# Four graph layers on Trainium2: the end after the GRU with Prelu on ScalarE, centred attention vectors, the last residual and bias through matmuls with diag(degree), and new orders

## The chip, the cores and the metric

The kernel runs on the 8 cores of one Trainium2 chip, each with two of the 16 graphs. A core has TensorE (PE in the profile), VectorE (DVE), ScalarE (ACT), GpSimd (POOL) and SyncE (SP). The metric is the device time in microseconds (us) of the slowest core; lower is better.

## The reference

Each graph has 512 nodes of 128 features and a dense weighted adjacency `adj`. Four layers follow one another, each in a residual with a layer norm:

```python
x = _layernorm(x + _L0_gnn_ref(x, adj, L0_gnn_kernel), axis=-1)       # relu(D adj' D x K)
x = _layernorm(x + _L1_gnn_ref(x, adj, nodemask, ...), axis=-1)       # gated graph network, 4 GRU layers
x = _layernorm(x + _L2_gnn_ref(x, adj, W_pre, a_snd, a_rec), axis=-1) # attention
x = _layernorm(x + _L3_gnn_ref(x, adj, weight, bias), axis=-1)        # normalised aggregation
```

The change touches what follows the GRU, and these parts of the reference are what it computes:

```python
# L2: h = x W_pre; e_s = h a_snd; e_r = h a_rec
logits = leaky_relu(e_s[:, :, None] + e_r[:, None, :], 0.2)
logits = where(adj + I > 0, logits, -1e9)
att = softmax(logits, axis=1);  out = einsum('bsr,bru->bsu', att, h)
# L3: d_inv = (sum(adj) + 1e-6) ** -0.5
z = (d_inv * adj * d_inv) @ x @ weight + bias
```

## The kernel before

The work is laid out by hand, engine by engine: every engine has its own block with its instructions in written order and waits on semaphores between them. No scheduler moves anything. A core holds both its graphs, X and Y, in SBUF as four row tiles (`t`) of 128 nodes; two tiles make a half (`h`). The two graphs take turns, so that one graph's vector work lies beside the other's matmuls.

The GRU runs as eight steps (`step(q)`, four layers by X and Y, from about 42 to 104 us). TensorE's products there are done in three parts of the faster fp32r type (`in_parts`: high x high, low x high, high x low).

After it, for each graph:

- `post_back` turns the state back to rows, `post_res` adds x1 and takes the moments (VectorE), `inverse_std` is GpSimd's power, `norm_state` makes the normed x2 on GpSimd.
- The attention vectors are `wa = W_pre a`. The state times `wa` (`last_times_wa`, 2 columns) gives `ecol`, to which VectorE adds the part of x1 (`sum_times_wa`) and minus the mean times `wa`'s sums (`centred_times_wa`), then scales it (`attention_terms`). `att_bcast` spreads the sender's column over a bank by four fp32 matmuls with the identity.
- `att_max` (VectorE) adds the mask and takes each row's maximum, `att_logits` (ScalarE, Identity with a bias) adds the other term, `att_lrelu` (VectorE) is the leaky maximum in place, `att_exp` (ScalarE) the exponential with its sum, `att_inverse` the reciprocal, `att_weight` (GpSimd) scales x2's rows by it into `xs`.
- `att_agg` is eight fp32 products of 256 columns (four tiles by two halves), `agg_copy` brings each half to SBUF, `att_lin` multiplies by `wpre` onto the residual that `att_lin_start` put into the bank. `keep_warm` is ten matmuls whose results are not used, between `att_lin_start(X)` and `att_bcast(Y)`.
- `att_moments`, `inverse_std`, `att_norm` give the normed input of the last layer, divided by the root of the degree (`xs`). A second scale, `rstd_inv`, and `att_shift` give ScalarE's `x3s`, the residual times the root of the degree, to which GpSimd adds the scaled bias (`add_bias`).
- `l3_agg(X)` is eight fp32 products again. For Y it is `l3_agg_in_parts`: `at_hi`/`at_lo` are split during the GRU (`split_at`, ScalarE at steps 5 and 6, GpSimd after the last `split_hT`), `xs_hi`/`xs_lo` after the norm, and 24 fp32r products of 256 columns follow (line 489).
- `l3_lin` multiplies by `w3`. X's residual is added by VectorE (`l3_res`), Y's by a matmul with the identity (`residual`). Then moments, power, and the last scale and shift, on ScalarE for three halves and on VectorE for Y's second.

TensorE's written order at the end is:

```python
            att_agg(X)
            att_lin_start(Y)
            att_lin(X)
            att_agg(Y)
            att_lin(Y)
            l3_agg(X)
            l3_agg_in_parts(0)
            l3_lin(X)
            l3_agg_in_parts(1)
            l3_lin(Y)
```

## Time and profile before

| what | us |
|---|---|
| time before, median of 2 runs | 140.14 (139.98 to 140.3) |
| the profiled execution's own time | 140.16 |
| its span, the slowest of 8 cores (core 2) | 138.4 (the cores: 135.1 to 138.4) |
| busy on that core: PE / DVE / ACT / POOL | 115.2 / 101.6 / 80.2 / 68.5 |

The profile is of one execution. The span runs from the first to the last instruction of a core; the time also has what lies around it, 1.76 us here. Durations of matmuls are modelled and overlap, so the pace of a row of matmuls is read from start to start. An fp32 matmul stands as two instructions, a transpose or an fp32r one as one. A buffer appears under the name of the tile that it shares: `hn_hi_x` and `hn_lo_x` are `xs_hi` and `xs_lo` at the end, and `a_lo_x` is `at_lo`. The end on core 2, in order: the last step's matmuls to 100.6 us, X's attention from 102.7 us, Y's from 112.6 us, the last layer from 124.2 us, the store to 138.4 us.

### The profile page before, as it was taken

The numbers are of one execution on the slowest core, as the hardware profiler recorded it, in microseconds if no ns is written. First come the engines' busy times: TensorE is split into PE (matmuls) and PEld (weight loads), VectorE is DVE, ScalarE is ACT, GpSimd is POOL, SyncE is SP. The second block draws the span as 40 slices with busy tenths as digits, with TensorE's granted clock in tenths as the row PEclk, the third lists the DMA queues.
The fourth block names the chain that finished last, engine by engine and source line by source line (L and its number), as shares of the span: only waits on it lengthen the run. The fifth ranks groups of instructions, "written<-read, shape, count | busy, mean of one in ns | idle before, by whom it ended". The sixth has DMA issues, their size and how long they took to land.

```text
span 138.4 us, 1846 instructions; the slowest of 8 cores (135.1 to 138.4 us)
## 1 busy us (share of the span) xinstructions
PE 115.2 (83%) x554; PEld 94.6 (68%) x554; DVE 101.6 (73%) x290; ACT 80.2 (58%) x167; POOL 68.5 (49%) x86
## 2 busy tenths in 40 slices
...
DMA packets 3753, 5.43 MB, mean 39 GB/s; under 512 B 928, under 2 KB 2080, under 8 KB 3744
## 3 DMA queue, kind: packets, MB, share of 16 engines
...
q8 instruction: 4, 0.07, 0.2%
...
## 4 chain that ended last, share of the span: by engine, by line
PE 56%; DVE 16%; POOL 8%; DMA 7%; issue 5%; ACT 3%; SPq 2%; POOLq 1%; DVEq 0%
DMA a_raw_y<-in_adj 7%; PE b_u L357 5%; PE b_u L359 5%; PE b_u L358 5%; PE b_agg L307 3%; PE b_r L359 3%; PE b_r L358 3%; PE b_r L357 3%; DVE rg L892 2%; PE b_z L357 2%; PE b_z L358 2%; PE b_t L351 2%; PE b_z L359 2%; POOL rstd_y L1189 2%; POOL x_y L1217 2%
## 5 line engine op out<-in xcount | busy, mean ns | idle before, releaser
L1243 POOL TENSOR_TENSOR hT_lo_y<-hT_y,hT_hi_y 128x512 fp32r<-128x512 f32 x4 | 5.7, 1422 | 14.5 <-ACT hT_hi_y L595 12.6
L1189 POOL TENSOR_TENSOR rstd_y<-ve_y,exps 128x2 f32<-128x2 f32 x8 | 6.6, 830 | 8.4 <-DVE ve_y L780 6.5
L892 DVE SCALAR_TENSOR_TENSOR rg<-rg,hb 128x512 f32<-128x512 f32 x8 | 8.6, 1074 | 2.7 <-ACT rg L654 2.7
L1243 POOL TENSOR_TENSOR hT_lo_x<-hT_x,hT_hi_x 128x512 fp32r<-128x512 f32 x4 | 5.2, 1294 | 10.5 <-ACT hT_hi_x L595 7.9
L654 ACT ACTIVATE rg<-b_r,half_b 128x512 f32<-128x512 f32 x8 | 5.5, 688 | 8.3 <-PE b_r L359 8.3
L641 ACT ACTIVATE uT_hi<-b_u 128x512 fp32r<-128x512 f32 x8 | 4.8, 595 | 9.5 <-PE b_u L359 9.5
L881 DVE TENSOR_TENSOR uT_lo<-b_u,uT_hi 128x512 fp32r<-128x512 f32 x8 | 5.5, 688 | 5.0 <-ACT uT_hi L641 5.0
L1235 POOL TENSOR_TENSOR wh_lo<-whht,wh_hi 128x384 fp32r<-128x384 f32 x4 | 4.7, 1170 | 8.5 <-ACT wh_hi L570 8.5
L1189 POOL TENSOR_TENSOR rstd_x<-ve_x,exps 128x2 f32<-128x2 f32 x8 | 6.1, 763 | 5.0 <-DVE ve_x L780 5.0
L659 ACT ACTIVATE zg<-b_z,half_b 128x512 f32<-128x512 f32 x8 | 5.5, 688 | 4.7 <-PE b_z L359 4.7
L664 ACT ACTIVATE ng<-rg,bih 128x512 f32<-128x512 f32 x8 | 5.8, 724 | 3.8 <-DVE rg L897 3.8
L357 PE MATMUL b_u<-a_hi_y,hn_hi_y 128*128 128x512 f32 x16 | 7.1, 442 | 0.8 <-ACT hn_hi_y L584 0.8
L357 PE MATMUL b_u<-a_hi_x,hn_hi_x 128*128 128x512 f32 x16 | 6.7, 420 | 0.9 <-ACT agg_y L578 0.9
L908 DVE SCALAR_TENSOR_TENSOR ng<-zg,ng 128x512 f32<-128x512 f32 x8 | 6.3, 790 | 1.1 <-ACT ng L664 1.0
L359 PE MATMUL b_u<-a_hi_y,hn_lo_y 128*128 128x512 f32 x16 | 6.8, 422 | 0.0
L358 PE MATMUL b_u<-a_lo_y,hn_hi_y 128*128 128x512 f32 x16 | 6.7, 421 | 0.0
L804 DVE CUSTOM_DVE_ANT_0 picked<-a_raw_x,ident 128x128 f32<-128x128 f32 x4 | 1.2, 292 | 7.5 <-DMA a_raw_x<-in_adj 7.5
L359 PE MATMUL b_u<-a_hi_x,hn_lo_x 128*128 128x512 f32 x16 | 6.3, 392 | 0.0
L358 PE MATMUL b_u<-a_lo_x,hn_hi_x 128*128 128x512 f32 x16 | 6.3, 391 | 0.0
L1230 POOL TENSOR_TENSOR a_lo_x<-at_y,at_hi 128x512 fp32r<-128x512 f32 x4 | 5.6, 1410 | 1.0 <-ACT at_hi L672 1.0
L897 DVE TENSOR_TENSOR rg<-b_xn,rg 128x512 f32<-128x512 f32 x8 | 5.5, 690 | 0.2
L650 ACT ACTIVATE hb<-b_hn,bhh 128x512 f32<-128x512 f32 x8 | 5.5, 682 | 0.2
...
## 6 DMA issues: line engine op xcount, KB each, us to landing
...
```

What stands on the lines that cost most here:

```text
L357: nc.tensor.matmul(bank[:], w_hi, m_hi, start=start, stop=False)
L358: nc.tensor.matmul(bank[:], w_hi, m_lo, start=False, stop=False)
L359: return nc.tensor.matmul(bank[:], w_lo, m_hi, start=False, stop=stop)
L650: nc.scalar.activation(hb[:], b_hn[:], ACT.Identity, bias=bhh[:, layer, 2:3], scale=0.5)
L654: nc.scalar.activation(rg[:], b_r[:], ACT.Tanh, bias=half_b[:, layer, 0:1], scale=0.25)\
L659: nc.scalar.activation(zg[:], b_z[:], ACT.Tanh, bias=half_b[:, layer, 1:2], scale=0.25)\
L664: nc.scalar.activation(ng[:], rg[:], ACT.Tanh, bias=bih[:, layer, 2:3], scale=0.5)\
L892: m = tick(nc.vector.scalar_tensor_tensor(rg[:], rg[:], 1.0, hb[:], ALU.add, ALU.mult))
L908: w = tick(nc.vector.scalar_tensor_tensor(ng[:], zg[:], 1.0, ng[:], ALU.subtract, ALU.mult))
L1189: nc.gpsimd.tensor_tensor(rstd[s][:, ts], ve[s][:, ts], exps[:, NT:NT + HT], ALU.pow)\
L1230: nc.gpsimd.tensor_tensor(at_lo[:, t, :], at[Y][:, t, :], at_hi[:, t, :].bitcast(F32), ALU.subtract).then_inc(at_lo_ready, 1)
L1243: nc.gpsimd.tensor_tensor(hT_lo[s][:], hT[s][:], hT_hi[s][:].bitcast(F32), ALU.subtract)\
```

## The change

Everything before the last GRU layers stays, but for a constant matrix and the vectors made from it.

- *Prelu.* `att_logits` uses ScalarE's Prelu with slope 0.2 in place of Identity; VectorE's `att_lrelu` is gone. ScalarE does logits and exponentials of a half together for X, and in pairs for Y.
- *Centred vectors.* GpSimd makes `centre = I - 1/128` once; the matmul that made `wa`'s sums now makes `wa_c = centre @ wa`, and the states are multiplied by `wa_c`. `centred_times_wa` is gone.
- *Broadcast.* `att_bcast` is four transposes instead of four fp32 matmuls.
- *Last residual and bias.* `diag3` holds diag(degree) in four tiles a graph, made by ScalarE in steps 5 and 6 at the places of `split_at`. `l3_lin_start` puts the bias by a matmul with the identity, and degree times `xs` by two matmuls with `diag3` a half, into the bank. `x3s`, `rstd_inv`, `att_shift`, `add_bias`, `l3_res` are gone; ScalarE's `l3_norm` reads the banks.
- *Y's last aggregation* is fp32, as X's: 8 products for 24. Both `split_at` and `split_xs3` are gone.
- *Orders* of all four engines after the GRU.

```diff
             def att_bcast(s):
                 pe.wait_ge(ecol_ready[s], 1)
                 for t in range(NT):
-                    last = nc.tensor.matmul(es_bank[s][:, cols(t)], ecol[s][:, 0, t:t + 1].to_broadcast([P, P]),
-                                            ident[:], start=True, stop=True)
+                    last = nc.tensor.transpose(es_bank[s][:, cols(t)], ecol[s][:, 0, t:t + 1].to_broadcast([P, P]),
+                                               ident[:])
...
+            def l3_agg(s, th):
+                aggregate("l3", s, half(th), xs[s], at[s], lambda t: (xs3_ready[s], t // HT + 1))
+
+            def l3_lin_start(s, h):
+
+                pe.wait_ge(xs3_ready[s], h + 1)
+                if h == 0:
+                    pe.wait_ge(bias3s_ready[s], 1)
+                    pe.wait_ge(diag3_ready[s], NT)
+                residual(lin_banks["l3"][s][h], bias3s[s], h)
+                for t in half(h):
+                    nc.tensor.matmul(lin_banks["l3"][s][h][:, cols(t)], diag3[s][:, t, :], xs[s][:, t, :],
+                                     start=False, stop=False)
...
-            att_agg(X)
+            att_agg(X, range(NT))
+            att_lin(X)
             att_lin_start(Y)
-            att_lin(X)
-            att_agg(Y)
+            att_agg(Y, half(0))
+            l3_agg(X, 0)
+            l3_lin_start(X, 0)
+            att_agg(Y, half(1))
+            l3_agg(X, 1)
+            l3_lin_start(X, 1)
             att_lin(Y)
-            l3_agg(X)
-            l3_agg_in_parts(0)
             l3_lin(X)
-            l3_agg_in_parts(1)
+            l3_agg(Y, 0)
+            l3_lin_start(Y, 0)
+            l3_agg(Y, 1)
+            l3_lin_start(Y, 1)
             l3_lin(Y)
...
             def att_logits(s, t):

                 act.wait_ge(umax_ready[s], t + 1)
-                nc.scalar.activation(att[s][:, t, :], att[s][:, t, :], ACT.Identity, bias=ecol[s][:, 1, t:t + 1])\
+                nc.scalar.activation(att[s][:, t, :], att[s][:, t, :], ACT.Prelu, bias=ecol[s][:, 1, t:t + 1], alpha=SLOPE)\
                     .then_inc(logit_ready[s], 1)
...
-            step(5, after_u=[lambda: split_at(0)], last=[lambda: split_at(1)])
-            step(6, after_u=[lambda: split_at(2)], last=[lambda: split_at(3)])
...
+            step(5, after_u=[lambda: degree_diagonal(X, 0), lambda: degree_diagonal(X, 1)],
+                 last=[lambda: degree_diagonal(X, 2), lambda: degree_diagonal(X, 3)])
+            step(6, after_u=[lambda: degree_diagonal(Y, 0), lambda: degree_diagonal(Y, 1)],
+                 last=[lambda: degree_diagonal(Y, 2), lambda: degree_diagonal(Y, 3)])
...
             pool.wait_ge(consts_ready, 4)
+            nc.gpsimd.tensor_scalar(centre[:], ident[:], 1.0, -1.0 / C, ALU.mult, ALU.add).then_inc(consts_ready, 1)
...
-            for t in range(NT):
-                split_at(t)
             inverse_std("gru", X, 0)
             inverse_std("gru", X, 1)
             norm_state(X, 0)
             norm_state(X, 1)
+            att_weight(X, 0)
+            att_weight(X, 1)
             inverse_std("gru", Y, 0)
+            inverse_std("gru", Y, 1)
+            att_weight(X, 2)
+            att_weight(X, 3)
             norm_state(Y, 0)
```

On TensorE, at the start of Y's attention aggregation, stood (`b_r`, `b_xn` are Y's banks, `b_agg`, `b_lin` X's, `att` the weights, `at` the transposed adjacency, `xs` the scaled rows):

```order
L307 MATMUL b_r<-att_y,xs_y 128x256
L307 MATMUL b_xn<-att_y,xs_y 128x256
L322 MATMUL b_z<-wpre,agg_y 128x128 x2
L322 MATMUL b_hn<-wpre,agg_y 128x128 x2
L307 MATMUL b_agg<-at_x,xs_x 128x256 x2
L307 MATMUL b_lin<-at_x,xs_x 128x256 x2
L307 MATMUL b_agg<-at_x,xs_x 128x256 x2
L307 MATMUL b_lin<-at_x,xs_x 128x256 x2
L489 MATMUL b_r<-at_hi,hn_hi_x 128x256
L489 MATMUL b_r<-a_lo_x,hn_hi_x 128x256
```

and now stands:

```order
L301 MATMUL b_r<-att_y,xs_y 128x256
L301 MATMUL b_xn<-att_y,xs_y 128x256
L301 MATMUL b_r<-att_y,xs_y 128x256
L301 MATMUL b_xn<-att_y,xs_y 128x256
L301 MATMUL b_agg<-at_x,xs_x 128x256 x2
L301 MATMUL b_lin<-at_x,xs_x 128x256 x2
L308 MATMUL b_t<-bias3s_x,ident 128x256
L485 MATMUL b_t<-xs_x,diag_x 128x128 x2
L301 MATMUL b_r<-att_y,xs_y 128x256
L301 MATMUL b_xn<-att_y,xs_y 128x256
L301 MATMUL b_r<-att_y,xs_y 128x256
L301 MATMUL b_xn<-att_y,xs_y 128x256
```

Y's attention products are now cut in two halves, with half of X's last aggregation, X's bias and two diagonal matmuls after the first.

On ScalarE, from the first logits on, stood (L682 logits, L689 exponentials, L578 copies):

```order
L682 ACTIVATE att_x<-att_x,ecol_x 128x512 x4
L689 ACTIVATE att_x,den_x<-att_x,nmx_x 128x512 x4
L682 ACTIVATE att_y<-att_y,ecol_y 128x512 x4
L578 ACTIVATE agg_x<-b_agg 128x256
L689 ACTIVATE att_y,den_y<-att_y,nmx_y 128x512
L578 ACTIVATE agg_x<-b_lin 128x256
L689 ACTIVATE att_y,den_y<-att_y,nmx_y 128x512 x3
L578 ACTIVATE agg_y<-b_r 128x256
L578 ACTIVATE agg_y<-b_xn 128x256
```

and now stands (L659 Prelu logits, L666 exponentials, L559 copies):

```order
L659 ACTIVATE att_x<-att_x,ecol_x 128x512 x2
L666 ACTIVATE att_x,den_x<-att_x,nmx_x 128x512 x2
L659 ACTIVATE att_x<-att_x,ecol_x 128x512 x2
L666 ACTIVATE att_x,den_x<-att_x,nmx_x 128x512 x2
L659 ACTIVATE att_y<-att_y,ecol_y 128x512
L559 ACTIVATE agg_x<-b_agg 128x256
L659 ACTIVATE att_y<-att_y,ecol_y 128x512
L559 ACTIVATE agg_x<-b_lin 128x256
L666 ACTIVATE att_y,den_y<-att_y,nmx_y 128x512 x2
L659 ACTIVATE att_y<-att_y,ecol_y 128x512 x2
L666 ACTIVATE att_y,den_y<-att_y,nmx_y 128x512 x2
L559 ACTIVATE agg_y<-b_r 128x256
```

X's logits and exponentials alternate by halves, and only one of Y's logits now stands ahead of X's first copy and one ahead of the second, where all four stood ahead of both.

On GpSimd, from Y's state norm on, stood (L1189 powers, L1217 state norm, L1196 attention weights, L1210 the second scale):

```order
L1189 TENSOR_TENSOR rstd_y<-ve_y,exps 128x2
L1217 TENSOR_SCALAR x_y<-y_y,moments_y,rstd_y 128x128 x2
L1189 TENSOR_TENSOR rstd_y<-ve_y,exps 128x2
L1196 TENSOR_TENSOR xs_x<-x_x,rden_x 128x128 x4
L1217 TENSOR_SCALAR x_y<-y_y,moments_y,rstd_y 128x128 x2
L1196 TENSOR_TENSOR xs_y<-x_y,rden_y 128x128 x4
L1189 TENSOR_TENSOR rstd_x<-ve_x,exps 128x2 x2
L1210 TENSOR_TENSOR rstd_inv_x<-ve_inv_x,exps 128x2 x2
L1189 TENSOR_TENSOR rstd_y<-ve_y,exps 128x2 x2
```

and now stands, from X's state norm on (L1100 powers, L1114 state norm, L1107 attention weights):

```order
L1114 TENSOR_SCALAR x_x<-y_x,moments_x,rstd_x 128x128 x4
L1107 TENSOR_TENSOR xs_x<-x_x,rden_x 128x128 x2
L1100 TENSOR_TENSOR rstd_y<-ve_y,exps 128x2 x2
L1107 TENSOR_TENSOR xs_x<-x_x,rden_x 128x128 x2
L1114 TENSOR_SCALAR x_y<-y_y,moments_y,rstd_y 128x128 x4
L1100 TENSOR_TENSOR rstd_x<-ve_x,exps 128x2 x2
L1107 TENSOR_TENSOR xs_y<-x_y,rden_y 128x128 x4
L1100 TENSOR_TENSOR rstd_y<-ve_y,exps 128x2 x2
```

The two powers of X after its attention (`rstd_x`, the second pair) now stand ahead of Y's four weights `xs_y`, where they stood behind them.

## Rows read from the trace of the kernel before

**Rows 1.** The cores: core, span, mean granted TensorE clock

```profile
core 2: 138.4 us, clock 0.935
```

**Rows 2.** Timeline of GpSimd (POOL), core 2: start, us, instruction [idle before <-releaser]

```profile
89.24 4.25 POOL L1230 TENSOR_TENSOR a_lo_x<-at_y,at_hi 128x512 fp32r<-128x512 f32 x3
94.48 1.31 POOL L1230 TENSOR_TENSOR a_lo_x<-at_y,at_hi 128x512 fp32r<-128x512 f32 x1 [0.99 <-ACT at_hi L672]
```

**Rows 3.** Timeline of VectorE (DVE), core 2, in the last X step and after

```profile
90.76 1.57 DVE L892 SCALAR_TENSOR_TENSOR rg<-rg,hb 128x512 f32<-128x512 f32 x1 [0.53 <-ACT rg L654]
...
94.68 1.66 DVE L913 SCALAR_TENSOR_TENSOR hT_x<-qz,ng 128x512 f32<-128x512 f32 x1
...
102.03 0.41 DVE L952 SCALAR_TENSOR_TENSOR ecol_x<-moments_x,minus_wsum,ecol_x 128x4 f32<-128x4 f32 x2
...
104.35 0.69 DVE L966 CUSTOM_DVE_ANT_0 att_x<-att_x,b_t 128x512 f32<-128x512 f32 x1 [0.24 <-PE b_t L459]
...
108.25 0.69 DVE L987 SCALAR_TENSOR_TENSOR att_x<-att_x 128x512 f32<-128x512 f32 x1
...
119.23 0.48 DVE L772 BATCH_NORM_STATS2 stats_x<-b_t 128x6 f32<-128x128 f32 x2
...
119.96 0.16 DVE L1001 SCALAR_TENSOR_TENSOR ve_x<-moments_x,deg_x 128x2 f32<-128x2 f32 x1
...
121.98 0.73 DVE L793 TENSOR_SCALAR xs_x<-b_t,moments_x,rstd_x 128x128 f32<-128x128 f32 x2 [0.39 <-POOL rstd_x L1189]
```

**Rows 4.** Timeline of TensorE (PE), core 2, from the last step on

```profile
96.40 0.44 PE L449 MATMUL b_agg<-ident,hT_x 128*128 128x128 f32 x2 [0.84 <-DVE hT_x L913]
...
102.70 1.61 PE L459 MATMUL b_t<-ident,ecol_x 128*128 128x128 f32 x8 [2.06 <-DVE ecol_x L960]
...
107.02 1.19 PE L314 MATMUL b_t<-x_x,ident 128*128 128x256 f32 x2 [0.24 <-DVE mx_x L966]
...
108.50 3.40 PE L429 MATMUL b_hn<-hT_hi_y,wh_hi 128*128 128x512 f32 x10
112.58 1.16 PE L459 MATMUL b_z<-ident,ecol_y 128*128 128x128 f32 x8 [0.67 <-DVE ecol_y L960]
113.73 0.70 PE L307 MATMUL b_agg<-att_x,xs_x 128*128 128x256 f32 x2
...
119.47 0.70 PE L307 MATMUL b_r<-att_y,xs_y 128*128 128x256 f32 x2 [0.27 <-POOL xs_y L1196]
```

**Rows 5.** Windows, core 2: stretch, length, busy by engine (xinstructions), PEclk, DMA

```profile
119.40:133.70 14.30, 14.16 (x84) 12.22 (x84) 11.50 (x59) 7.55 (x22) 11.11 (x18) 1.00 0.00 1
103.30:110.00 6.70, 6.46 (x24) 5.72 (x24) 6.42 (x24) 3.46 (x7) 3.08 (x4) 0.50 0.00 0
```

**Rows 6.** Timeline of ScalarE (ACT), core 2, in the attention

```profile
105.08 2.56 ACT L682 ACTIVATE att_x<-att_x,ecol_x 128x512 f32<-128x512 f32 x4 [2.88 <-DVE mx_x L966]
...
113.16 0.72 ACT L689 ACTIVATE att_x<-att_x,nmx_x 128x512 f32<-128x512 f32 x1 [0.64 <-DVE att_x L987]
...
117.06 0.38 ACT L578 ACTIVATE agg_x<-b_agg 128x256 f32<-128x256 f32 x1
```

**Rows 7.** Timeline of GpSimd (POOL), core 2, in the attention and at the end

```profile
114.62 0.40 POOL L1196 TENSOR_TENSOR xs_x<-x_x,rden_x 128x128 f32<-128x128 f32 x1 [0.23 <-DVE rden_x L993]
...
133.84 0.70 POOL L1189 TENSOR_TENSOR rstd_y<-ve_y,exps 128x2 f32<-128x2 f32 x1 [0.41 <-DVE ve_y L1048]
```

**Rows 8.** Chain that ended last, core 2: start us, us, what

```profile
123.95 0.45 PE b_hn L322 x4
124.39 0.86 PE b_agg L307 x4
```

**Rows 9.** Windows, core 2, of the instructions of line 489 alone

```profile
127.86:129.36 1.50, 1.50 (x12) 1.46 (x12) 1.00 0.00 0
```

**Rows 10.** Windows, core 6

```profile
100.60:103.90 3.30, 3.30 (x16) 3.30 (x16) 2.56 (x7) 0.51 (x1) 2.01 (x3) 0.50 0.00 0
```

**Rows 11.** Groups of instructions, ScalarE: busy, mean ns of one, idle before

```profile
L557 ACT ACT_TABLE_LOAD x1 | 1.3, 1283 | 0.8 <-PEq L1339 0.8
```

More of the change, by code:

```diff
@@ L75, in gnn_kernel @@
         avec = sb("avec", [P, 2])
+        centre = sb("centre", [P, P])
         wa = sb("wa", [P, 2])
-        minus_wsum = sb("minus_wsum", [P, 2])
+        wa_c = sb("wa_c", [P, 2])
         bias3 = sb("bias3", [P, C])
@@ L276, in attention_vectors, with centred_vectors @@
                 nc.tensor.matmul(b_z[:, 0:2], wpret[:], avec[:], start=True, stop=True).then_inc(wa_done, 1)
-            def wa_sums():
+            def centred_vectors():
                 pe.wait_ge(wa_ready, 1)
-                nc.tensor.matmul(b_z[:, 2:4], ones[:], wa[:], start=True, stop=True).then_inc(wa_done, 1)
+                pe.wait_ge(consts_ready, 5)
+                nc.tensor.matmul(b_z[:, 2:4], centre[:], wa[:], start=True, stop=True).then_inc(wa_done, 1)
             def times_wa(bank, s):
                 for t in range(NT):
-                    last = nc.tensor.matmul(bank[:, 2 * t:2 * t + 2], hT[s][:, cols(t)], wa[:], start=True, stop=True)
+                    last = nc.tensor.matmul(bank[:, 2 * t:2 * t + 2], hT[s][:, cols(t)], wa_c[:], start=True, stop=True)
                 return last
@@ L478, in att_lin @@
                     linear("att", s, h, wpre, False)
[L480 to L504 removed]
+            def l3_agg(s, th):
[9 more added lines that the diff above has]
+                                     start=False, stop=False)
             def l3_lin(s):
                 for h in HALVES:
[L508 to L515 removed]
+                    linear("l3", s, h, w3, False)
             turn_adj(X, range(NT))
@@ L621, in first_times_wa, with l3_norm, degree_diagonal @@
                                      scale=0.5).then_inc(x1wa_ready, 1)
-            def normalise(kind, s, h, scale, dst, ready, src=None):
-                act.wait_ge(shift_ready[kind][s], h + 1)
+            def l3_norm(s, h):
+                act.wait_ge(shift_ready[s], h + 1)
                 for t in half(h):
-                    summed = lin_banks[kind][s][h][:, cols(t)] if src is None else src[:, t, :]
-                    last = nc.scalar.activation(dst[s][:, t, :], summed, ACT.Identity,
-                                                bias=shift[s][:, t:t + 1], scale=scale[s][:, t:t + 1])
-                last.then_inc(ready[s], 1)
+                    last = nc.scalar.activation(xo[s][:, t, :], lin_banks["l3"][s][h][:, cols(t)], ACT.Identity,
+                                                bias=shift[s][:, t:t + 1], scale=rstd[s][:, t:t + 1])
+                last.then_inc(out_ready[s], 1)
+            def degree_diagonal(s, t):
+                if t == 0:
+                    act.wait_ge(deg3_ready[s], 1)
+                nc.scalar.activation(diag3[s][:, t, :], ident[:], ACT.Copy, scale=deg3[s][:, t:t + 1])\
+                    .then_inc(diag3_ready[s], 1)
             def restore_diagonal(s):
@@ L818, in degrees @@
                     m.then_inc(deg3_ready[s], 1)
-            def inverse_deg3(s):
-                dve.wait_ge(deg3_ready[s], 1)
-                nc.vector.reciprocal(inv_deg3[s][:], deg3[s][:])
             def at_copy(s, t):
```

241 lines of the change are left out of this document (59 added, 182 removed).

## The prediction

> **What bounds the kernel now.** Read first the cores: core 2 is the slowest, with a span of 138.4 us [rows 1]. The profiled execution took 140.16 us, so 1.76 us lie around the span; the median shown is 140.14 us, so I add straight to 140.16. All times below are core 2's. The change leaves all but the end alone, so read next, in order of time, the four compute engines from 90 us on. Three places set the end.
>
> *The last X step.* GpSimd splits `at_y` from 89.24 to 93.5 us and at 94.48 us [rows 2]. VectorE's `rg` takes 1.57 us there and `hT_x` 1.66, where a SCALAR_TENSOR_TENSOR of that shape otherwise takes 0.69 [rows 3]. TensorE waits 0.84 us for that `hT_x` [rows 4].
>
> *The way into the attention.* TensorE is all but idle from 100.6 to 102.7 us, waiting for `ecol_x`, and has a granted clock of 0.50 (1.2 GHz) from 103.3 to 110.0 us [rows 4, 5]. It broadcasts Y's vector at 112.58 us and starts X's attention aggregation at 113.73 us [rows 4]. ScalarE starts X's last exponential only at 113.16 us, since each waits for VectorE's leaky maximum [rows 3, 6].
>
> *The end.* From its start on Y's attention aggregation, 119.47 us, to 133.68 us TensorE hardly stops: 14.16 us busy of 14.30 at full clock (1.00, 2.4 GHz) [rows 4, 5]. Its order there is full: Y's 8 products, Y's linear, X's 8, Y's 24 in parts, the two last linears. So each matmul added here costs its own length, and each saved on VectorE, ScalarE or GpSimd costs or gives nothing unless TensorE comes to wait.
>
> **The change, part by part.**
>
> 1. *GpSimd's `split_at` goes* (4 of some 1.4 us) [rows 2]. `rg` returns to 0.69 us, so ScalarE's `ng` and with it `hT_x` come 0.9 us sooner, and `hT_x` itself is about 1 us shorter: it ends near 94.4 us, before TensorE is done with the matmuls ahead of it (95.40 us). The first transpose starts at 95.40 instead of 96.40 us: **-1.0 us**, and all the rest of that step is paced by TensorE. Bounds: 0 (if ScalarE's new `degree_diagonal` took the place) to -1.0. I take -1.0: the diagonals are 8 small activations, each at most the 0.62 us of a 512-wide one [rows 6], two in the place of one, where ScalarE otherwise waits for TensorE. GpSimd's other work in that stretch is unchanged, so no new operation stands against VectorE there.
>
> 2. *Centred vectors.* Two VectorE operations on `ecol_x` go, 0.45 us from 102.03 to 102.48 [rows 3], and they sit on TensorE's wait: **-0.45 us**. The X broadcast as four transposes ends before VectorE is done with `hT_y` anyway. VectorE's first X maximum, at 104.35 us before, comes at 102.8: `ng` may start at 101.2 and `hT_y` ends at 102.77. The new matrix `centre` is one GpSimd operation in the 3 us before the first adjacency rows land: nothing.
>
> 3. *Prelu.* The 8 VectorE operations of 0.69 us go, and ScalarE's activation stays one of four in 2.56 us, 0.62 from start to start [rows 3, 6]. X's maxima are there at 103.5, 104.1, 105.0 and 105.6 us; ScalarE then runs four Prelus of 0.62 and four exponentials of 0.72 nearly without a wait, and starts the last one at 108.2 instead of 113.16. `ecol_y` is ready at 109.7. But TensorE comes to it behind two residual matmuls (1.48 us cold, from start to start in [rows 4]) that wait for the fourth X maximum, and ten `keep_warm` matmuls. Until 110.1 us the clock stays at the lower level, if its low stretch lies where it did: residuals to 107.1, seven matmuls of 0.43 us to 110.1, three of 0.22 us to 110.8. So Y's broadcast moves from 112.58 to 110.8 us, **-1.8 us** in all, and its four transposes take about 0.6 us for 1.15: X's aggregation starts at 111.4 us for 113.73.
>
> 4. *The order up to Y's first product.* X's eight products end as before, 3.3 and 3.7 us after their start, so at 114.7 and 115.1. ScalarE then has, in this order, copy (0.28), Prelu of Y (0.62), copy (0.38): the second copy lands at 116.0. X's linear half takes 0.61 us to its end (116.6). VectorE: one reciprocal first, then statistics, aggregates and `ve_x`, 0.89 us [rows 3], 117.8. GpSimd: `rstd_x` 0.70 us [rows 7], to 118.5. Only then, by the new GpSimd order, `att_weight(Y, 0)`, 0.40 us [rows 7]: TensorE starts Y at 119.0 instead of 119.47. Of the 2.3 us won, **0.5 us** are left; Y's weights used to stand ahead of X's `inverse_std`, now they stand behind it. ScalarE is the other reason: its queue waits idle about 1.9 us for the first copy ahead of `att_logits(Y, 1)`, so the last `den_y` comes at 120.2 us, hardly sooner.
>
> 5. *TensorE from there.* One product of 256 columns in fp32 is 0.43 us (x4 in 0.86 us are two of them, as each is two instructions), one linear matmul of 128 columns 0.22 (x4 in 0.45), one product in parts 0.12 (12 in 1.50) [rows 8, 9]. Before: 14.2 us. After, in its order: half of Y's attention products 1.73, half of X's last 1.73, bias residual 0.43 and two diagonals 0.44, the same four again, together 8.66; Y's linear 0.87; X's 0.87: **10.4 us**. Here TensorE must wait for Y's normalisation: Y's linear is done in halves 9.3 and 9.7 us after the start, and statistics 0.89, `rstd_y` 0.70, `xs_y` 0.73 [rows 3, 7] and the steps between put its first product at 11.8. That is a **1.35 us** wait that X's aggregation used to cover. Then 4 products 1.73, bias and diagonals 0.87, again 1.73 and 0.87, the last linear 0.87 and 0.17 to its end: **6.3 us**. Sum 18.1 for 14.2, **+3.9 us**: diagonals and X's bias +2.6, fp32 for the parts +0.5 (8 x 0.43 for 24 x 0.12), the wait and small gaps +0.8.
>
> 6. *After the last matmul* the chain is the one of before: statistics [rows 3], `rstd_y`, `xo_y`, the store. The two halves of the last linear now end 0.43 us apart where it was 0.95, and VectorE needs 0.81 us a half, so the second waits: **+0.35 us**. `l3_res` (0.42 us a half) goes for X, but X's output is not last.
>
> Sum: -0.5 + 3.9 + 0.35 = **+3.75 us**, span 142.1, time **143.9 us**.
>
> What is not in the rows: a matmul with `diag3`. Bounds: 0.12 us (a product in parts) and 0.43 us (one of 256 columns); 4 a graph, so -0.8 to +1.7 us on the sum. I take 0.22, the linear matmul of the same shape and type. Prelu: between the 0.62 us of the activation in its place and that plus the 0.69 of the operation that it replaces; one of the eight stands on the chain (item 4), so 0 to +0.7 us. I take 0, the activation's row. A table load for Prelu: D below.
>
> **The rivals.**
>
> *A. TensorE grows cold at the end (145.3 us).* Between Y's residuals (117.3 us) and 119.0 TensorE has nothing, and 0.5 us of gaps before that. Before the low stretch of [rows 5] it was idle for 2.1 us. If this new gap brings one low stretch as long as core 6's from 100.6 to 103.9 [rows 10], fp32 products take 1.48/0.87 = 1.7 times as long over 3.4 us: +1.4 us. Against it: the busy rest around the gap. With eight cores and the slowest counting, one is enough.
>
> *B. The wait of 1.35 us or the cold front shrinks (142.0).* If no low stretch comes at 103 us, since the idle time is 1.6 us instead of 2.1, `keep_warm` ends before `ecol_y` is there and everything from Y's broadcast is 1.0 us earlier: 142.9. If Y's normalisation overlaps better too, up to 0.9 less. For it: core 6's low stretch was only half as long as core 2's [rows 5, 10].
>
> *C. Not slower (138.4).* The lead of 2.3 us at X's aggregation reaches the end, because TensorE's additions lie in waits. It decides whether TensorE waits over 3 us after 119 us for something other than its own queue. Before, it did for 0.27 us [rows 4], and the new waits are for the results of its own matmuls. 140.16 - 2.3 + 0.5 for the wider last halves and one unhidden product = 138.4.
>
> *D. Table loads (150 or more).* Exp and Prelu now alternate on ScalarE eight times. One table load takes 1283 ns [rows 11]. If Prelu needed its own table, five loads stood ahead of X's second copy and three after it: 6.4 to 10.3 us. Against it: the built program has one load, at its start, as before. The Trainium skill (ScalarE: Activation LUTs, Table sets: the hidden batching unit) says to batch calls by set since every switch costs a load and a drain, about 2.7 us; by its figure the estimate would be 13 to 21 us. The order of the program speaks against any switch.
>
> **How the numbers follow.** The forecast 0.60, A 0.18, B 0.13, C 0.07, D 0.02. The forecast's own range is 143.0 to 144.8 (a diagonal matmul between 0.17 and 0.3 us, starts of Y off by 0.5 us). The range of 8 in 10 is cut at 141.4 (some of B and C left out) and 146.2 (A with two cores' phases, a dearer Prelu or diagonal). Faster or slower by 2%, about what a measurement of this kernel can tell from no change, is under 137.3 or over 142.9. Slower: nearly all of the forecast's 0.60, minus 0.07 for its low end, 0.18, 0.02, and 0.02 of B: 0.75. Faster: part of C: 0.03. Within: 0.22.
>
> **What would show it.** Right: no VectorE operation of 1.5 us near 91 us and no wait ahead of the first `b_agg` transpose; Y's broadcast behind the last `keep_warm` matmul without a wait, near 110.8; Y's attention products starting near 119.0 on a wait for GpSimd's `xs_y`; a TensorE wait of over 1 us for VectorE's `xs_y` near 130; the last linear ending near 137. Wrong: Y's products starting before 117.5; diagonal matmuls under 0.15 us; no wait near 130; a second table load; a granted clock of 0.50 after 117 us (then A); the last linear before 135.

## The result and the profile after

The changed kernel takes 143.4 us (median) against 139.79 us for the kernel before in the same runs: a ratio of 1.0242, with a 95% interval of 1.0194 to 1.029. The ratio leaves out the executions in which the cores of one die ran longer at a lower granted clock, as one of 156.38 us, so it is not the quotient of the two medians. The kernel is slower, by some 3.4 us; that it is so by 2% or more is not settled, as the interval begins just under that. The forecast was 143.9 us with a range of 141.4 to 146.2.

The profiled execution took 143.15 us, its slowest core, core 7, 141.4. Rows of before are core 2's, rows of after core 7's, so only distances between rows are compared. The slowest core:

```profile
core 7: 141.4 us, clock 0.938
```

TensorE's timeline, core 7, answers to [rows 4]: start, us, instruction, and in brackets the idle time ahead with what ended it.

```profile
93.88 0.38 PE L443 MATMUL b_agg<-ident,hT_x 128*128 128x128 f32 x2
...
99.68 0.96 PE L453 MATMUL b_t<-ident,ecol_x 128*128 128x128 f32 x4 [1.61 <-DVE ecol_x L923]
...
105.72 4.69 PE L423 MATMUL b_hn<-hT_hi_y,wh_hi 128*128 128x512 f32 x10
110.24 0.60 PE L453 MATMUL b_z<-ident,ecol_y 128*128 128x128 f32 x4
110.68 0.60 PE L301 MATMUL b_agg<-att_x,xs_x 128*128 128x256 f32 x2
...
118.08 0.70 PE L301 MATMUL b_r<-att_y,xs_y 128*128 128x256 f32 x2 [1.28 <-POOL xs_y L1107]
...
122.07 0.61 PE L485 MATMUL b_t<-xs_x,diag_x 128*128 128x128 f32 x4
122.51 0.60 PE L301 MATMUL b_r<-att_y,xs_y 128*128 128x256 f32 x2
...
130.07 1.13 PE L301 MATMUL b_r<-at_y,xs_y 128*128 128x256 f32 x4 [1.27 <-DVE xs_y L769]
...
135.82 0.61 PE L316 MATMUL b_hn<-w,agg_y 128*128 128x128 f32 x4
```

No wait stands ahead of the first `b_agg` transpose. Y's broadcast follows the ten `keep_warm` matmuls without a wait. Y's first attention product waits 1.28 us for GpSimd, and Y's last aggregation 1.27 us for VectorE. Four diagonal instructions take 0.44 us (122.07 to 122.51).

VectorE's timeline, same core, for [rows 3]:

```profile
89.25 0.69 DVE L864 SCALAR_TENSOR_TENSOR rg<-rg,hb 128x512 f32<-128x512 f32 x1 [0.47 <-ACT rg L641]
...
92.19 0.69 DVE L885 SCALAR_TENSOR_TENSOR hT_x<-qz,ng 128x512 f32<-128x512 f32 x1
...
108.17 0.29 DVE L923 TENSOR_TENSOR ecol_y<-ecol_y,rstd_y 128x8 f32<-128x8 f32 x1 [0.51 <-POOL rstd_y L1100]
...
110.88 0.69 DVE L929 CUSTOM_DVE_ANT_0 att_y<-att_y,b_z 128x512 f32<-128x512 f32 x1 [2.35 <-PE b_z L453]
```

`rg` and `hT_x` are back to 0.69 us from 1.57 and 1.66. `ecol_y` is ready at 108.46, but its broadcast starts at 110.24: it is TensorE that is late, and VectorE then waits 2.35 us for it.

ScalarE and GpSimd between X's and Y's products ([rows 6, 7] before):

```profile
101.91 1.34 ACT L659 ACTIVATE att_x<-att_x,ecol_x 128x512 f32<-128x512 f32 x2 [2.28 <-DVE mx_x L929]
...
113.90 0.39 ACT L559 ACTIVATE agg_x<-b_agg 128x256 f32<-128x256 f32 x1 [1.57 <-PE b_agg L301]
114.19 0.71 ACT L659 ACTIVATE att_y<-att_y,ecol_y 128x512 f32<-128x512 f32 x1
```

```profile
116.08 0.72 POOL L1100 TENSOR_TENSOR rstd_x<-ve_x,exps 128x2 f32<-128x2 f32 x1 [3.97 <-DVE ve_x L959]
116.96 0.70 POOL L1100 TENSOR_TENSOR rstd_x<-ve_x,exps 128x2 f32<-128x2 f32 x1 [0.16 <-DVE ve_x L959]
117.63 0.76 POOL L1107 TENSOR_TENSOR xs_y<-x_y,rden_y 128x128 f32<-128x128 f32 x2
```

Two Prelus take 1.34 us. Y's weights `xs_y` stand behind both of X's `rstd_x`, as the new order has it. The windows of core 7 (stretch, length, busy by engine, PEclk) answer to [rows 5]:

```profile
118.00:136.50 18.50, 17.08 (x96) 15.26 (x96) 6.29 (x33) 5.05 (x14) 3.96 (x8) 1.00 0.04 14
...
107.25:110.00 2.75, 2.75 (x8) 2.07 (x8) 0.73 (x6) 0.06 (x1) 2.58 (x6) 0.50 0.02 6
```

From Y's first attention product to the last matmul the granted clock is the full one, 2.4 GHz, on all cores; `keep_warm`, all of it on this core, runs at 1.2 GHz. ScalarE's groups still have one table load:

```profile
L538 ACT ACT_TABLE_LOAD x1 | 1.3, 1283 | 0.8 <-PEq L1221 0.8
```

**Stages of every kernel.** Each figure is the median over the eight cores of a distance between two starts in the timelines of the one profiled execution. P1 is VectorE's first `hn_lo` to its third (`step(0)` and into `step(1)`); P2 its sixth `hn_lo` to the first `b_agg` transpose; B from there to X's first attention product; C to Y's; D to the end of the last matmul; E to the span's end. What lies between P1 and P2 takes the same in all by the median, 24.3 us. "Sum" is the difference of all six from before; "timed" is the measured ratio's distance from 1, times 140 us.

| kernel | P1 | P2 | B | C | D | E | sum | timed |
|---|---|---|---|---|---|---|---|---|
| before | 22.19 | 21.93 | 17.26 | 5.74 | 14.21 | 4.65 | | |
| after | 21.57 | 20.91 | 16.35 | 7.40 | 18.35 | 4.97 | +3.6 | +3.4 |
| e1_no_diag | 21.56 | 20.91 | 16.50 | 7.40 | 15.92 | 5.04 | +1.3 | +1.1 |
| e2_cover | 21.56 | 20.91 | 16.46 | 7.40 | 17.13 | 5.03 | +2.5 | +1.9 |
| e3_gpsimd_split | 21.57 | 22.04 | 15.87 | 7.40 | 18.36 | 5.02 | +4.3 | +3.8 |
| e4_weights_first | 21.56 | 20.91 | 16.48 | 5.96 | 18.51 | 4.98 | +2.4 | +1.9 |
| k1_warm5 | 21.57 | 20.91 | 15.42 | 7.40 | 18.35 | 4.98 | +2.6 | +3.5 |
| f1_orders | 21.48 | 20.91 | 16.14 | 5.96 | 17.29 | 4.99 | +0.8 | +0.9 |
| f2_no_diagonals | 22.37 | 20.93 | 16.20 | 6.05 | 15.29 | 4.61 | -0.5 | 0.0 |
| b1_fp32_alone | 22.77 | 20.92 | 17.35 | 5.75 | 14.48 | 4.69 | 0.0 | -0.6 |
| b2_prelu_alone | 22.38 | 21.92 | 16.23 | 5.39 | 14.26 | 4.70 | -1.1 | -1.6 |
| g1_prelu_fp32 | 22.39 | 20.93 | 16.54 | 5.38 | 14.54 | 4.61 | -1.6 | -1.5 |
| g2_three_parts | 22.39 | 20.93 | 15.98 | 5.39 | 14.53 | 4.62 | -2.1 | -2.9 |
| g3_warm5 | 22.81 | 20.93 | 15.31 | 5.39 | 14.54 | 4.62 | -2.4 | -2.6 |

The six stages account for the measured difference within 0.6 us in all kernels but two (g2_three_parts, 0.8, and k1_warm5, 0.9). What lies ahead of the first `hn_lo` is in no stage and differs from core to core, 24.3 to 29.0 us. D, C, P2 and E are alike on nearly all cores of a kernel, P1 and B are not, so small differences in those two count for little. Where the change lost is D, +4.1, and C, +1.7; what it won is P2, -1.0, B, -0.9, and P1, -0.6, which nobody had meant.

### The profile page after: what moved, and what is told of

It is laid out like the page before. It is cut to its first block, busy times and chain, and to the rows that moved or that the text cites. A ratio compares the mean times of both kernels' runs of the same rounds, so it can differ in the third digit from the quotient of the medians.

```text
span 141.4 us, 1799 instructions; the slowest of 8 cores (138.7 to 141.4 us)
## 1 busy us (share of the span) xinstructions
PE 119.3 (84%) x558; PEld 98.3 (69%) x558; DVE 93.2 (66%) x264; ACT 76.6 (54%) x161; POOL 55.0 (39%) x75
## 4 chain that ended last, share of the span: by engine, by line
PE 65%; DVE 15%; DMA 7%; issue 3%; SPq 3%; ACT 2%; POOL 2%; POOLq 1%; DVEq 0%
DMA a_raw_y<-in_adj 7%; PE b_u L351 6%; PE b_u L353 6%; PE b_u L352 6%; PE b_hn L423 3%; PE b_r L301 3%; PE b_r L353 3%; PE b_r L352 3%; PE b_r L351 3%; PE b_z L352 3%; PE b_z L351 2%; PE b_agg L301 2%; PE b_lin L301 2%; PE b_z L353 2%; PE b_xn L301 2%
## 5 line engine op out<-in xcount | busy, mean ns | idle before, releaser
L1100 POOL TENSOR_TENSOR rstd_x<-ve_x,exps 128x2 f32<-128x2 f32 x8 | 6.1, 762 | 17.3 <-DVE ve_x L756 11.4
L1100 POOL TENSOR_TENSOR rstd_y<-ve_y,exps 128x2 f32<-128x2 f32 x8 | 5.7, 716 | 15.6 <-DVE ve_y L959 8.6
L1133 POOL TENSOR_TENSOR hT_lo_y<-hT_y,hT_hi_y 128x512 fp32r<-128x512 f32 x4 | 5.1, 1284 | 13.4 <-ACT hT_hi_y L576 12.7
L864 DVE SCALAR_TENSOR_TENSOR rg<-rg,hb 128x512 f32<-128x512 f32 x8 | 6.6, 823 | 2.5 <-ACT rg L641 2.5
L748 DVE BATCH_NORM_STATS2 stats_y<-b_z 128x6 f32<-128x128 f32 x4 | 1.0, 289 | 10.7 <-PE b_z L316 10.7
L352 PE MATMUL b_u<-a_lo_y,hn_hi_y 128*128 128x512 f32 x16 | 7.2, 450 | 0.0
```

What stands on the lines that cost most here:

```text
L352: nc.tensor.matmul(bank[:], w_hi, m_lo, start=False, stop=False)
L864: m = tick(nc.vector.scalar_tensor_tensor(rg[:], rg[:], 1.0, hb[:], ALU.add, ALU.mult))
L1100: nc.gpsimd.tensor_tensor(rstd[s][:, ts], ve[s][:, ts], exps[:, NT:NT + HT], ALU.pow)\
L1133: nc.gpsimd.tensor_tensor(hT_lo[s][:], hT[s][:], hT_hi[s][:].bitcast(F32), ALU.subtract)\
```

## The experiments

The theory: the loss is what TensorE does from Y's first product on (diagonals, the bias, a wait that the new order leaves uncovered), and the order on GpSimd eats most of what Prelu wins ahead of it. The rivals: the time goes to the clock, or Prelu and the missing splits win nothing in the first place.

**1. e1_no_diag: the changed kernel without `diag3` and bias.** It leaves out the last residual and the bias of both graphs.

```diff
-            l3_lin_start(X, 0)
...
-                    linear("l3", s, h, w3, False)
+                    linear("l3", s, h, w3, True)
```

> The changed kernel without l3_lin_start: neither the bias nor the residual of the last layer is computed, and the last linear starts its bank itself. Theory (TensorE paces the end, each matmul costs its length): the 4 bias matmuls (0.43 us) and 8 diagonal ones (0.22) go, 3.5 us in all, of which the last Y half's copy wait gives back about 0.3; from Y's first attention product to the last matmul 15.2 us instead of 18.35; time -3.2 us. Rival (they lie in TensorE's waits for the normalisation): the wait near Y's last aggregation grows by what X's part loses, and the stretch stays above 16.6 us, time -1.7 us.

Ratio 1.0078 (1.0042 to 1.0113). D is 15.92 us, between the 15.2 of the theory and the 16.6 of its rival: it falls by 2.4 us, not by the whole 3.5 us of the instructions left out (8 of bias at 0.22 us, 16 of diagonals at 0.11). TensorE, core 7:

```profile
127.46 1.13 PE L301 MATMUL b_r<-at_y,xs_y 128*128 128x256 f32 x4 [1.27 <-DVE xs_y L765]
...
132.00 0.71 PE L316 MATMUL b_z<-w,agg_y 128*128 128x128 f32 x4 [0.81 <-ACT agg_y L555]
```

The wait for `xs_y` stays at 1.27 us, and a new one of 0.81 appears for ScalarE's copy, which Y's diagonals had covered. So the diagonals and the bias cost 2.4 us and hide 0.8 to 1.1.

**2. e2_cover: Y's attention whole, ahead of X's last aggregation.**

```diff
-            att_agg(Y, half(0))
+            att_agg(Y, range(NT))
+            att_lin(Y)
             l3_agg(X, 0)
             l3_lin_start(X, 0)
-            att_agg(Y, half(1))
             l3_agg(X, 1)
             l3_lin_start(X, 1)
-            att_lin(Y)
```

> The changed kernel with TensorE's order changed alone: all of Y's attention products, Y's linear, and then all of X's last aggregation, as in the kernel before. Theory (the wait of 1.27 us for xs_y comes from the order that halves Y's attention): no wait longer than 0.2 us before Y's last aggregation, a new one of 0.3 us for the copies of agg_y; the stretch from Y's first product to the last matmul 17.2 us instead of 18.35, time -1.1 us. Rival (the wait is VectorE's and GpSimd's own length): it stays, 18.3 us.

Ratio 1.0139 (1.0051 to 1.0226); D falls by 1.22 us. The same products, with another neighbour, and no wait ahead of Y's aggregation (TensorE, core 7):

```profile
127.22 0.61 PE L316 MATMUL b_u<-w,agg_x 128*128 128x128 f32 x4
127.67 1.03 PE L301 MATMUL b_r<-at_y,xs_y 128*128 128x256 f32 x4
```

The wait of 1.27 us is the order's, as said. D shows it; the time alone does not, as the interval reaches into that of the changed kernel.

**3. e3_gpsimd_split: four GpSimd subtractions put back where `split_at` stood,** on other data; nothing reads the result.

```diff
+            for t in range(NT):
+                pool.wait_ge(u_done, STEPS - 1)
+                nc.gpsimd.tensor_tensor(at_spare[:, t, :], a_raw[Y][:, t, :], a_raw[X][:, t, :], ALU.subtract)
```

> The changed kernel with four GpSimd subtractions of 128x512, two SBUF inputs, put back where split_at stood (their result is used by nobody). Theory (they hold VectorE up): rg of the last X step 1.5 us instead of 0.69, hT_x over 1.2 us, TensorE waits 0.8 us ahead of the first b_agg transpose, time +0.9 us. Rival (it was ScalarE's at_hi in that stretch that made the wait): rg stays at 0.69, no wait, time +0.

GpSimd, VectorE and TensorE of core 1:

```profile
89.00 5.96 POOL L1164 TENSOR_TENSOR at_spare<-a_raw_y,a_raw_x 128x512 f32<-128x512 f32 x4
```

```profile
90.52 1.58 DVE L865 SCALAR_TENSOR_TENSOR rg<-rg,hb 128x512 f32<-128x512 f32 x1 [0.48 <-ACT rg L642]
...
93.73 1.78 DVE L881 SCALAR_TENSOR_TENSOR ng<-zg,ng 128x512 f32<-128x512 f32 x1
95.55 0.69 DVE L886 SCALAR_TENSOR_TENSOR hT_x<-qz,ng 128x512 f32<-128x512 f32 x1
```

```profile
96.30 0.44 PE L444 MATMUL b_agg<-ident,hT_x 128*128 128x128 f32 x2 [0.98 <-DVE hT_x L886]
```

The wait of 0.98 us is back on every core, and P2 with it (22.04). It is enough that GpSimd works there; here `ng` is held up and not `hT_x`, since the four subtractions end at 94.96. The ratio, 1.0274 (1.0205 to 1.0344), lies above the changed kernel's but its interval holds that too: 0.9 us were expected, and the two ratios differ by 0.45 us. B shows where the rest went, 15.87 us for 16.35. The low clock ends 14.1 us after the first transpose here (median), as with the wait in the kernel before (13.8), and 15.3 us after it in the changed kernel; counted from VectorE's sixth `hn_lo` it ends at 36.2 us in both. So without the wait the transposes come 1.1 us sooner but the full clock does not, `keep_warm` takes longer (4.0 us from its start to Y's broadcast for 3.6), and B gives part of the gain back.

**4. e4_weights_first: GpSimd's `att_weight(Y, 0)` ahead of X's `inverse_std`.**

```diff
+            att_weight(Y, 0)
             inverse_std("att", X, 0)
+            att_weight(Y, 1)
             inverse_std("att", X, 1)
-            for t in range(NT):
-                att_weight(Y, t)
```

> The changed kernel with GpSimd's order changed alone: att_weight(Y, 0) ahead of X's first inverse_std after the attention, att_weight(Y, 1) ahead of the second. Theory (the order keeps Y's first product waiting, 1.28 us): TensorE starts Y directly behind Y's residual matmuls, from the first b_agg transpose to Y's first attention product 22.3 us instead of 23.65, the rest unchanged at 18.35, time -1.4 us. Rival (Y's reciprocals or X's normalisation are late next): the start comes sooner, but the wait returns ahead of X's half or of Y's second half, and the stretch grows to 19.5, time -0.3 us.

Ratio 1.0138 (1.0073 to 1.0202). GpSimd and TensorE, core 7:

```profile
114.46 0.40 POOL L1107 TENSOR_TENSOR xs_y<-x_y,rden_y 128x128 f32<-128x128 f32 x1 [3.41 <-DVE rden_y L951]
114.81 0.72 POOL L1100 TENSOR_TENSOR rstd_x<-ve_x,exps 128x2 f32<-128x2 f32 x1
```

```profile
114.94 0.67 PE L301 MATMUL b_r<-att_y,xs_y 128*128 128x256 f32 x2
```

The wait of 1.28 us is gone and C is 5.96 for 7.40: GpSimd's order alone cost 1.4 us.

**5. f1_orders: the edit of 4, and a smaller one in place of 2:** Y's attention products stay cut in halves, and `att_lin(Y)` alone moves ahead of X's second half.

```diff
             att_agg(Y, half(1))
+            att_lin(Y)
             l3_agg(X, 1)
             l3_lin_start(X, 1)
-            att_lin(Y)
```

> The changed kernel with both orders mended: GpSimd's as in e4_weights_first, and on TensorE Y's linear directly behind Y's second half of attention products, ahead of X's second half. Theory (the two add up, since one sits ahead of Y's first product and the other behind it): first b_agg transpose to Y's first product 22.4 us, from there to the last matmul 17.4 us, time -2.1 us against the changed kernel, ratio to before 1.007 to 1.012. Rival (one wait, seen twice): the stretch stays at 18.5 us, time as e4_weights_first.

Ratio 1.0067 (1.003 to 1.0104), clear of the changed kernel's interval. The two repairs add. No wait stands ahead of Y's last aggregation here either, though the halves are still cut: what uncovered it was that Y's linear stood behind X's second half, and not the halving. What is left over the kernel before is above all D (17.29 for 14.21), where the diagonals are.

**6. f2_no_diagonals: f1_orders with the residual and the bias of before** (`x3s`, `add_bias`, and the reciprocal of the degree), in the orders of f1_orders but for ScalarE's, where `att_logits(Y, 1)` and `att_exp(Y, 0)` now stand each one place earlier against X's two copies.

```diff
-                residual(lin_banks["l3"][s][h], bias3s[s], h)
...
+                        residual(lin_banks["l3"][s][h], x3s[s], h)
```

> f1_orders without the diagonals: the last residual and bias as in the kernel before (x3s on ScalarE, bias on GpSimd, X added on VectorE, Y by two matmuls); Prelu, centred vectors, transposes, fp32 and no splits as in the changed kernel. Theory (what the change wins ahead of Y stays, and TensorE's 2.6 us of diagonals and bias go): first product 22.4 us after the first b_agg transpose, 14.6 to 15 us from there to the last matmul, time 138.3 to 139.0 us, ratio to before 0.988 to 0.993. Rival (x3s and the bias for Y now arrive late, as GpSimd has 8 more operations there): TensorE waits for x3s_y over 0.5 us, ratio 0.995 to 1.0.

Ratio 0.9999 (0.9966 to 1.0032), where 0.988 to 0.993 was expected: missed. D is 2.0 us shorter than in f1_orders, but 0.76 us longer than in g2_three_parts below, which does the same products in the order of before, and C is 0.66 longer. Most of both is one thing, in the places where TensorE's new order puts a linear straight behind its own aggregation. TensorE, core 2 of f2_no_diagonals:

```profile
112.65 0.71 PE L322 MATMUL b_t<-wpre,agg_x 128*128 128x128 f32 x4
113.63 0.71 PE L322 MATMUL b_u<-wpre,agg_x 128*128 128x128 f32 x4 [0.26 <-ACT agg_x L557]
...
123.39 0.61 PE L322 MATMUL b_t<-w,agg_x 128*128 128x128 f32 x4
124.12 0.68 PE L322 MATMUL b_u<-w,agg_x 128*128 128x128 f32 x4
```

and of g2_three_parts:

```profile
114.06 0.61 PE L322 MATMUL b_t<-wpre,agg_x 128*128 128x128 f32 x4
114.58 0.71 PE L322 MATMUL b_u<-wpre,agg_x 128*128 128x128 f32 x4
...
125.12 0.61 PE L322 MATMUL b_t<-w,agg_x 128*128 128x128 f32 x4
125.57 0.61 PE L322 MATMUL b_u<-w,agg_x 128*128 128x128 f32 x4
```

From the first half to the second it is 0.98 and 0.73 us in the new order, 0.52 and 0.45 in the old, which has Y's residual matmuls or half of Y's aggregation between a product and its linear while ScalarE copies. The changed kernel has the first of these places too, so C would stay above g2_three_parts' (5.96 for 5.39 in f1_orders) with GpSimd's order mended. These rows are of kernels that differ in other orders too; no run changed this alone. The rival's wait for `x3s_y` did not come, though its ratio did. E is 4.61: with `residual` between them the two halves of the last linear are apart again, and the 0.3 to 0.4 us of the tail are back.

**7. b1_fp32_alone: the kernel before with Y's last aggregation in fp32 and no splits.**

```diff
-            def l3_agg_in_parts(th):
...
-            l3_agg_in_parts(0)
+            l3_agg(Y, (0,))
```

> The kernel BEFORE with one part of the change alone: Y's last aggregation in fp32 in the same places of TensorE's order, and no split_at and split_xs3 on any engine. Theory (the splits cost 0.9 to 1.0 us in the last X step, fp32 costs 0.5 us more at the end): no wait ahead of the first b_agg transpose, from Y's first attention product to the last matmul 14.7 us instead of 14.2, time against before -0.4 us (ratio 0.997). Rival (Y's norm was covered by the parts alone, so fp32 brings the wait): the stretch over 15.5 us, time +0.5 us.

Ratio 0.9957 (0.9915 to 1.0): at most a small gain. P2 falls by 1.0 us as in the changed kernel, and D rises by 0.27 us where the forecast had 0.5. P1 is 0.6 us longer in this profile, so that the stages sum to nothing.

**8. b2_prelu_alone: the kernel before with Prelu and no `att_lrelu`.**

```diff
-...ACT.Identity, bias=ecol[s][:, 1, t:t + 1])
+...ACT.Prelu, bias=ecol[s][:, 1, t:t + 1], alpha=SLOPE)
...
-            att_lrelu(X, 0)
```

> The kernel BEFORE with Prelu in place of Identity and VectorE's 8 leaky maxima gone, no order changed otherwise. Theory (by the orders, the attention is paced by GpSimd's and TensorE's queues and not by the leaky maximum): Prelu takes 0.62 us from start to start and brings no table load; from the first b_agg transpose to Y's first attention product 22.3 to 23.1 us (before: median 23.0), time -0.3 us at most 0.6. Rival (the exponentials were the pace): that stretch 21 us or less, time -2 us.

Ratio 0.9883 (0.9826 to 0.994), where 0.3 us were expected: missed. I had taken Prelu's gain as hidden behind Y's chain. GpSimd of core 2, of before:

```profile
108.29 1.23 POOL L1189 TENSOR_TENSOR rstd_y<-ve_y,exps 128x2 f32<-128x2 f32 x1 [3.52 <-DVE ve_y L780]
```

and GpSimd, VectorE and TensorE of core 2 of this kernel, to be read beside [rows 4]:

```profile
107.47 0.72 POOL L1183 TENSOR_TENSOR rstd_y<-ve_y,exps 128x2 f32<-128x2 f32 x1 [3.18 <-DVE ve_y L780]
```

```profile
110.66 0.17 DVE L960 TENSOR_TENSOR ecol_y<-ecol_y,rstd_y 128x8 f32<-128x8 f32 x1 [0.92 <-POOL rstd_y L1183]
```

```profile
107.69 3.90 PE L429 MATMUL b_hn<-hT_hi_y,wh_hi 128*128 128x512 f32 x10
111.42 1.05 PE L459 MATMUL b_z<-ident,ecol_y 128*128 128x128 f32 x8
```

`ecol_y` ends 14.9 us after the first transpose (110.83), where before Y's broadcast waited for it until 16.2 us after (112.58). Two things come together there: VectorE has fewer operations ahead of `post_res(Y, 1)`, and GpSimd's `rstd_y` takes 0.72 us where before it took 1.23, on all cores, with the leaky maximum of 108.25 [rows 3] beside it. X's aggregation comes 1.0 us earlier in B. C is 0.35 shorter, and the wait of 0.27 us for `xs_y` [rows 4] is gone from all cores; that this is because the exponentials no longer wait for VectorE is argued from the order and not shown by a run of its own.

**9 and 10. g1_prelu_fp32: parts 7 and 8 together. g2_three_parts: the centred vectors and the transposed broadcasts as well.** Both in the orders of before.

> The kernel before with two parts of the change alone: Prelu on ScalarE in place of VectorE's leaky maxima, and Y's last aggregation in fp32 without its splits. Theory: the two gains sit in different places and add. Prelu alone measured 0.9883, fp32 alone 0.9957, so their product, 0.984, is expected (about -2.2 us on 140.7). Marks: no wait ahead of the first b_agg transpose, from there to Y's first attention product 21.5 us (Prelu alone 21.6), from there to the last matmul 14.5. Rival: fp32's gain was only that of the clock's state in that run, and the ratio stays at Prelu's 0.988.

> The same, and the centred attention vectors and the transposed broadcasts as well, without the diagonals and in the order of before. Theory: X's broadcast comes 5.8 us after the first b_agg transpose instead of 6.3, and all of X's chain with it, so 0.5 us less again: ratio 0.980. Rival: Y's broadcast and X's aggregation stand behind keep_warm and post_res(Y,1), which the centred vectors don't move; then X's half microsecond is lost there and the ratio stays at 0.984.

g1_prelu_fp32: 0.9892 (0.9845 to 0.9939), nearer to its rival's 0.988 than to 0.984. P2 falls by 1.0 us, but B is 0.3 us longer than with Prelu alone; the low clock ends 14.8 us after the first transpose here and 13.8 there (medians), as in experiment 3. It is not only the two cores that had 10.24 us of it: B is 16.5 to 16.65 us on five of the others, too. What fp32 adds to Prelu's gain is in the stages, and the time does not tell it from nothing.

g2_three_parts: **0.9792** (0.9713 to 0.987), 137.68 us against 140.75, as expected, though the interval holds the rival's 0.984 as well. It is faster than both kernels; than the one before by 2% or more is not settled. TensorE, core 2:

```profile
109.74 0.60 PE L307 MATMUL b_agg<-att_x,xs_x 128*128 128x256 f32 x2
...
115.13 0.60 PE L307 MATMUL b_r<-att_y,xs_y 128*128 128x256 f32 x2
```

X's broadcast comes 5.8 us after the first transpose, and Y's first product follows X's aggregation by 5.39 us without a wait. But the way of the gain is the rival's in part: Y's broadcast, behind `keep_warm`, comes only 0.1 us sooner than in g1_prelu_fp32 (15.55 for 15.65, medians). What makes B 0.56 shorter is the broadcast itself, 0.44 us as transposes for 0.89 as fp32 matmuls.

**11 and 12. k1_warm5 and g3_warm5: five `keep_warm` matmuls for ten,** in the changed kernel and in g2_three_parts.

```diff
-            keep_warm(10, b_hn)
+            keep_warm(5, b_hn)
```

> The changed kernel with five keep_warm products in place of ten, nothing else. Theory: of the gap between Prelu's worth alone (-1.6 us) and what it gave here, a part is that Y's broadcast stood behind the ten: on the cores where they run at the low clock to their end it came 16.4 us after the first b_agg transpose though ecol_y was ready at 14.6. With five it comes at 14.7 to 15.2 on all cores, X's aggregation at 15.6 to 16, Y's first product 0.5 to 0.9 us earlier (23.0 to 23.2 after): ratio to before 1.018. Rival: ScalarE, DVE and GpSimd set Y's first product (its weights stand behind X's inverse_std), and the ratio stays 1.024; or the clock stays low longer and it is 1.03.

> The kernel g2_three_parts with five keep_warm products in place of ten. Theory: where all ten run at the low clock they end after ecol_y is ready, and five fewer (2.2 us at 0.43 each at the low clock, 1.2 at the full one) let Y's broadcast start when ecol_y is there; with Prelu it is ready earlier, so up to 1 us is to be had: ratio 0.975 to 0.98. Rival: with fewer products the clock stays low longer, X's aggregation runs at the low one (0.30 per column pair more), and the ratio is 0.98 or worse, with a low stretch that reaches past Y's broadcast.

TensorE, core 2 of k1_warm5:

```profile
104.96 2.69 PE L423 MATMUL b_hn<-hT_hi_y,wh_hi 128*128 128x512 f32 x5
107.75 1.00 PE L453 MATMUL b_z<-ident,ecol_y 128*128 128x128 f32 x4
```

Y's broadcast now comes 14.6 us after the first transpose on all cores (15.8 to 16.4 in the changed kernel), and B falls by 0.9 and 0.7 us, less than the 1.3 us by which the broadcast moved, as it now takes 0.80 us at the low clock for 0.44. So `keep_warm` did hold it back. The times don't confirm a gain: 1.025 (1.0188 to 1.0313) and 0.9815 (0.9738 to 0.9893), where 1.018 and 0.975 to 0.98 were expected: both missed, each with its neighbour's ratio in its interval. Whether five are better on the whole stays open.

## Why the prediction came out, step by step

1. **The GpSimd splits, -1.0 us**: P2 fell by 1.02 us, and experiment 3 brought the wait back. Right.
2. **Centred vectors, -0.45 us**: X's broadcast came 5.80 us after the first transpose for 6.30. Right, though in g2_three_parts little of it was left behind `keep_warm` (experiment 10).
3. **Prelu and Y's broadcast**: forecast 15.4 us after the first transpose, found 15.8 to 16.4; X's aggregation 16.35 for the forecast 16.0. The place was right, behind `keep_warm`, and its size off: from the first of the ten to the broadcast it took 4.0 to 4.5 us, not 3.7, for the low clock reached further into them than forecast: it ended 15.0 to 16.2 us after the first transpose and not at 14.7 (10.24 us of it on three cores, 6.83 on the others). Experiment 11 shows the 0.9 us that this held back.
4. **The order up to Y's first product**: forecast 23.6 us after the first transpose, found 23.75, and on the wait for `xs_y` that was named. The two halves of it, B 0.35 us late and C 0.2 us short, cancel. Experiment 4 gives the order's price, 1.4 us.
5. **TensorE from there, 18.1 us**: found 18.35. The wait of 1.35 us measured 1.27 (experiment 2), a diagonal instruction 0.11 us as taken, fp32 +0.27 in place of +0.5 (experiment 7). What was too small is the way from Y's first product to Y's last aggregation, 12.0 us for 11.8, and the small gaps.
6. **The tail, +0.35 us**: E rose by 0.32, and by nothing once the halves were apart again (experiment 6).

The step that failed is the first sentence of the argument, that the change leaves all but the end alone. P1 became 0.6 us shorter, unforeseen. Without it the kernel would have taken about 144.0 us; the sum of the steps 1 to 6 was too low by about 0.4 us (D and B above), and the two errors nearly cancel. That the forecast is as near as 0.5 us is in part luck. Of the rivals none came: no low clock from Y's first product to the last matmul, the low stretch at 100 us not shorter, Y's lead not carried to the end, one table load.

Where P1's 0.6 us come from can be seen, though not why. VectorE and GpSimd in GRU step 0, core 2 of before:

```profile
36.60 1.82 DVE L892 SCALAR_TENSOR_TENSOR rg<-rg,hb 128x512 f32<-128x512 f32 x1 [0.28 <-ACT rg L654]
```

```profile
36.60 4.17 POOL L1223 TENSOR_TENSOR a_lo_y<-a_raw_y,a_hi_y 128x512 fp32r<-128x512 f32 x3
```

and core 7 of after:

```profile
34.56 0.69 DVE L864 SCALAR_TENSOR_TENSOR rg<-rg,hb 128x512 f32<-128x512 f32 x1 [0.26 <-ACT rg L641]
```

```profile
34.58 4.26 POOL L1120 TENSOR_TENSOR a_lo_y<-a_raw_y,a_hi_y 128x512 fp32r<-128x512 f32 x3
```

In the kernel before GpSimd is 0.002 to 0.004 us ahead on seven of the eight cores, and VectorE takes 1.82 us. On core 1 VectorE is 0.003 us ahead, and takes 0.69:

```profile
35.16 0.69 DVE L892 SCALAR_TENSOR_TENSOR rg<-rg,hb 128x512 f32<-128x512 f32 x1 [0.27 <-ACT rg L654]
```

```profile
35.16 4.26 POOL L1223 TENSOR_TENSOR a_lo_y<-a_raw_y,a_hi_y 128x512 fp32r<-128x512 f32 x3
```

After, VectorE is 0.01 to 0.02 us ahead on all cores and takes 0.69. The step is 1.13 us shorter, and the next 0.45 longer. The Trainium skill (SBUF — State Buffer, SBUF: two separate sides) says that whichever of the two starts first gets the shared ports for its whole instruction, where VectorE's has two inputs in SBUF, as `rg` has; the VectorE side of these rows agrees. On GpSimd's side the first subtraction takes 1.80 us for 1.28 when VectorE is first, and the second 1.26 for 1.71, so the three together grow by 0.09 us only. All seven kernels that keep the two VectorE reciprocals of the degree, the one before among them, take 13.5 us from the first `hn_lo` to the second by the median, and VectorE takes 1.8 us for `rg` on 49 of their 56 cores; the seven that lack them take 12.4, and 0.69 us on all 56. But VectorE idles for 2.9 us behind those, long ahead of `rg`, so what moved it by 0.02 us was not found, and no run put the reciprocals alone to the test.
